# The opening of a graph-attention kernel put in another order on four engines

## The diff under test

On SyncE the first adjacency and the x of units 1 and 2 go out earlier, and the x of units 4 and 5 to 7 are loaded apart. The two attention vectors get a semaphore each. W1's low half is made half on VectorE, half on GpSimd (`split_w1`), and later. `first_scales` works on four columns in place of eight. Unit 0's z is transposed graph by graph as it is ready. `first_h_high` writes the high half from PSUM before it updates PSUM in place for the low half. `first_pair` interleaves the first two column tiles: their high-half terms, a transpose of unit 1's probabilities, and then their low-half terms. Several operations of units 0 to 4 change place on VectorE, ScalarE and GpSimd, and some of GpSimd's wait for VectorE's progress.

```diff
     def start():
+        load_adj(0)
         load_x(0, 1, x_in[0])
-        load_adj(0)
         sp.wait_ge(x_in[0], 16)
...
         load_adj(1)
+        load_x(2, 1, x_in[2])
         sp.wait_ge(adj_landed, 16)
         load_adj(2)
-        load_x(2, 1, x_in[2])
-        sp.wait_ge(adj_second_in, 16)
-        load_adj(3)
         first = 0
...
             first += count
+        spread_sj(2)
+        load_x(3, 1, x_in[3])
+        sp.wait_ge(adj_second_in, 16)
+        load_adj(3)
         store_mask(0)
...
         store_mask(2)
-        load_x(3, 1, x_in[3])
-        spread_sj(2)
         for tile, src in ((c1_rows, beta1), (b2_rows, b2), (g1_rows, g1)):
...
     def first_step():
-        spread_sj(3)
+        sp.wait_ge(adj_landed, 32)
+        load_adj(4)
+        load_x(4, 1, x_in[4])
+        store_mask(3)
         for tile, src in ((g2_rows, g2), (beta2_rows, beta2)):
             sp.dma_start(tile[:, :, :], rows_of(src)).then_inc(rows_late, 16)
+        spread_sj(3)
         for tile, src in ((wi_rows, attn_w[1:L, 0:D]), (wj_rows, attn_w[1:L, D:2 * D])):
             sp.dma_start(tile[:, 1:L, :], src.rearrange("(o l) d -> o l d", o=1)
-                         .broadcast_to([P, L - 1, D])).then_inc(x_in[4], 16)
-        load_x(4, 4, x_in[4])
-        sp.wait_ge(adj_landed, 32)
-        load_adj(4)
+                         .broadcast_to([P, L - 1, D])).then_inc(x_in[5], 16)
         store_z(1)
         load_zt(1)
-        store_mask(3)
+        load_x(5, 3, x_in[5])
         store_z(2)
...
     def split_w1():
-        pool.wait_ge(sj_blocks_done, 1)
+        pool.wait_ge(leaky_done, 3)
         pool.wait_ge(w1_hi_done, 1)
-        pool.tensor_tensor(w1_lo[:, :, :], w1_raw[:, :, :], w1_hi[:, :, :].bitcast(F32), ALU.subtract
-                           ).then_inc(w1_split, 1)
+        pool.tensor_tensor(w1_lo[:, :, T:F], w1_raw[:, :, T:F], w1_hi[:, :, T:F].bitcast(F32), ALU.subtract
+                           ).then_inc(w1_split[1], 1)
     def split_w2():
-        pool.wait_ge(ht_lo_done, 1)
         pool.wait_ge(w2_hi_done, 1)
...
+    def first_scales(e):
+
+        pool.wait_ge(moments1_done, G * e + G)
+        need(pool, z1_done, G * e)
+        inverse_deviations(moments1[:, :, 1], moments1[:, :, 0], scratch[:, :, 0:G], minus_half[:, 0:G],
+                           norm_step, 4 * e)
+
+    def shift_rows(first, count):
+
+        part = slice(first, first + count)
+        pool.tensor_tensor(c1_rows[:, part, :], c1_rows[:, part, :], b2_rows[:, part, :], ALU.add
+                           ).then_inc(c1_done, 1)
+
     def normalise3(u):
...
         compare(2)
+        first_scales(0)
+        compare(3)
+        pool.wait_ge(rows_in, 16 * N_ROWS)
+        pool.wait_ge(x_lo_done, 2)
+        shift_rows(0, 1)
+        scale_residual(0)
         split_w1()
-        scales(0, close=False)
-        compare(3)
     def first_step():
         split_w2()
-        pool.wait_ge(rows_in, 16 * N_ROWS)
-        pool.tensor_tensor(c1_rows[:, :, :], c1_rows[:, :, :], b2_rows[:, :, :], ALU.add).then_inc(c1_done, 1)
-        scale_residual(0)
-        scales(1, close=False)
+        first_scales(1)
+        pool.wait_ge(x_lo_done, 3)
         shift_residual(0)
         scale_residual(1)
-        scales(2, close=False)
+        pool.wait_ge(leaky_done, 4)
+        shift_residual(1)
+        first_scales(2)
         compare(4)
-        shift_residual(1)
+        pool.wait_ge(sj_blocks_done, 3)
+        shift_rows(1, L - 1)
         pool.wait_ge(rows_late, 32)
...
         for k in range(KD):
+            act.activation(ht_hi[:, :, :].rearrange("p (b k) i -> p k b i", k=KD)[:, k],
+                           ps_mix[:, k, :].rearrange("p (b i) -> p b i", b=G), ACT.Identity,
+                           bias=col(beta1_cols, 0, k), scale=col(g1_cols, 0, k)
+                           ).then_inc((first_h_hi, ht_hi_done)[k], 1)
+        act.wait_ge(first_h_hi, 1)
+        act.wait_ge(ht_hi_done, 1)
+        for k in range(KD):
             act.activation(ps_mix[:, k, :], ps_mix[:, k, :], ACT.Identity, bias=col(beta1_cols, 0, k),
                            scale=col(g1_cols, 0, k)).then_inc(ht_step, 1)
-
-        act.wait_ge(ht_step, KD)
-        act.activation(ht_hi[:, :, :].rearrange("p (b k) i -> p k b i", k=KD),
-                       ps_mix[:, :, :].rearrange("p k (b i) -> p k b i", b=G), ACT.Copy).then_inc(ht_hi_done, 1)
...
     def start():
-        for tile, src in ((wj_rows, attn_w[0:1, D:2 * D]), (wi_rows, attn_w[0:1, 0:D])):
+        for tile, src, landed in ((wj_rows, attn_w[0:1, D:2 * D], attn_in[0]),
+                                  (wi_rows, attn_w[0:1, 0:D], attn_in[1])):
             act.dma_start(tile[:, 0:1, :], src.rearrange("(o l) d -> o l d", o=1).broadcast_to([P, 1, D])
-                          ).then_inc(attn_in, 16)
+                          ).then_inc(landed, 16)
         act.dma_start(bias_attn[:, :], attn_b.rearrange("(o l) -> o l", o=1).broadcast_to([P, L])
...
         act.wait_ge(x_in[0], 16)
+        x_high(0)
         act.dma_start(w1_raw[:, :, :], W1[0, :, :].rearrange("(k p) f -> p k f", p=P)).then_inc(w1_in, 16)
-        x_high(0)
         softmax_numerators(0)
...
         normalise1(0)
-        softmax_numerators(1)
         act.wait_ge(cols_done, 1)
         first_h_high()
+        softmax_numerators(1)
         pt_high(1)
...
                 x_high(2)
-            if c == 2:
+            if c == 3:
+                normalise1(1)
+            if c == 4:
                 pt_high(2)
-            if c == 5:
-                normalise1(1)
         softmax_numerators(3)
         act.wait_ge(x_in[3], 16)
+        h_high(1)
         x_high(3)
-        h_high(1)
+        pt_high(3)
         normalise1(2)
-        pt_high(3)
         load_table(ACT.Gelu)
...
+    def split_w1():
+
+        dve.wait_ge(w1_hi_done, 1)
+        dve.tensor_tensor(w1_lo[:, :, 0:T], w1_raw[:, :, 0:T], w1_hi[:, :, 0:T].bitcast(F32), ALU.subtract
+                          ).then_inc(w1_split[0], 1)
+
     def first_h_low():
+        dve.wait_ge(first_h_hi, 1)
         dve.wait_ge(ht_hi_done, 1)
+        dve.wait_ge(ht_step, KD)
         dve.tensor_tensor(ht_lo[:, :, :].rearrange("p (b k) i -> p k b i", k=KD),
...
         dve.wait_ge(sj_zeroed, 1)
-        dve.wait_ge(ident_done, 2)
-        dve.wait_ge(attn_in, 32)
+        dve.wait_ge(attn_in[0], 16)
         source_dots(0, 0)
+        dve.wait_ge(attn_in[1], 16)
         own_dots(0, G)
...
         x_low(0)
-        source_dots(1, 0)
-        own_dots(1, G)
-        own_scores(1, G)
+        source_dots(2, -2 * G)
         invert_sums(0)
         pt_low(0)
-        source_dots(2, 0)
+        source_dots(1, G)
+        own_dots(1, 2 * G)
+        own_scores(1, 2 * G)
         add_mix(0, 0)
+        statistics1(0, 0)
         add_mix(0, 1)
-        statistics1(0)
+        statistics1(0, 1)
         aggregate1(0)
+        split_w1()
         masked_scores(1)
...
         own_scores(2, G)
+        x_low(1)
+        first_h_low()
         masked_scores(2)
         leaky_minimum(2)
-        x_low(1)
         invert_sums(1)
-        first_h_low()
         pt_low(1)
-        source_dots(3, 0)
     def first_step():
-        act_low(0, 0)
         add_mix(1, 0)
         add_mix(1, 1)
-        act_low(0, 1)
         statistics1(1)
         aggregate1(1)
+        act_low(0, 0)
+        source_dots(3, 0)
+        act_low(0, 1)
         act_low(0, 2)
+        x_low(2)
         invert_sums(2)
+        act_low(0, 3)
+        dve.wait_ge(mask_stored, 48)
+        z_blocks(1)
+        act_low(0, 4)
         pt_low(2)
-        act_low(0, 3)
+        act_low(0, 5)
         own_dots(3, G)
         own_scores(3, G)
-        act_low(0, 4)
-        x_low(2)
-        act_low(0, 5)
-        dve.wait_ge(mask_stored, 48)
-        z_blocks(1)
+        masked_scores(3)
         act_low(0, 6)
-        masked_scores(3)
         leaky_minimum(3)
...
         aggregate1(2)
-        own_dots(4)
         h_low(1)
-        source_dots(4)
-        own_scores(4)
-        z_blocks(2)
         x_low(3)
...
         pt_low(3)
+        z_blocks(2)
+        own_dots(4)
+        source_dots(4)
+        own_scores(4)
...
     def transpose_first_z():
-        pe.wait_ge(z1_done, G)
-
         pe.wait_ge(res1_done, G)
-        for k in range(KD):
-            for b in range(G):
+        for b in range(G):
+            pe.wait_ge(z1_done, b + 1)
+            for k in range(KD):
                 last = pe.transpose(ps_mix[:, k, b * N:(b + 1) * N], z1[:, b * D + k * P:b * D + (k + 1) * P],
...
         def moving(tile, k):
...
-        if isinstance(u, int) and u == 0 and c == 0:
-            pe.wait_ge(w1_split, 1)
+        if isinstance(u, int) and u == 0 and c == KF // 2:
+            pe.wait_ge(w1_split[1], 1)
         if first_of is not None and c % (KF // 2) == 0:
...
         last.then_inc(hid_mm, 1)
+
+    def first_pair():
+
```

(52 more changed lines are left out.)

## The computation

```python
for l in range(3):
    si, sj = x @ attn_w[l, :256], x @ attn_w[l, 256:]
    scores = si[:, :, None] + sj[:, None, :] + attn_b[l]
    scores = where(scores >= 0, scores, 0.2 * scores)
    attn = softmax(where(mask, scores, -inf))          # mask: adjacency or diagonal
    h = layernorm(x + attn @ x, g1[l], beta1[l])
    ff = gelu(h @ W1[l] + b1[l]) @ W2[l] + b2[l]       # 256 -> 1024 -> 256
    x = layernorm(h + ff, g2[l], beta2[l])
return layernorm(x_input + x)
```

## The kernel as it stood

| what | before |
|---|---|
| median of 3 runs | 1250.31 us (1250.12 to 1251.18) |
| the profiled execution | 1251.87 us, span 1250.0 us |
| PE busy | 1189.7 us (95%) |
| DVE busy | 1067.4 us (85%) |
| ACT busy | 1074.8 us (86%) |
| POOL busy | 807.0 us (65%) |
| mean granted clock of TensorE | 0.988 |

### Profiler output for the unedited kernel

The page is one execution under the profiler, slowest core; times in us unless marked ns, Lnnn a source line. Parts: engine busy times, 40 slices in busy tenths (PEclk is TensorE's granted clock), DMA queues, the critical chain, the costliest instruction groups (busy, mean ns, idle before and its releaser), DMA issues.

```text
span 1250.0 us, 27384 instructions
## 1 busy us (share of the span) xinstructions
PE 1189.7 (95%) x7697; PEld 1071.7 (86%) x7697; DVE 1067.4 (85%) x2970; ACT 1074.8 (86%) x1918; POOL 807.0 (65%) x657
## 2 busy tenths in 40 slices
PE   1789999999999999999999999999999999999994
PEld 1579998998999898899989989998998898888984
DVE  6988988888898879888888888888899999999655
ACT  3659999999999989999999999998999888988861
POOL 6546777777645534654565455354588878887986
PEclk9889999999999999999999999999999999999997
DMA  6446333223222253222232222243333333333221
GB/s 213 142 123 212 126 127 119 85 92 106 65 68 71 91 161 136 91 95 86 85 101 68 70 74 61 68 154 108 96 103 109 100 112 101 107 101 114 100 86 51
DMA packets 120016, 130.72 MB, mean 105 GB/s; under 512 B 13928, under 2 KB 98188, under 8 KB 119948
## 3 DMA queue, kind: packets, MB, share of 16 engines
q1 hardware_dynamic: 118204, 127.55, 32.4%
q10 hardware_dynamic: 1744, 2.36, 0.6%
HBM read 83.51 MB, written 46.37 MB: 104 GB/s over the span
## 4 chain that ended last, share of the span: by engine, by line
PE 68%; DMA 7%; POOL 7%; issue 6%; DVE 5%; ACT 3%; SPq 2%; POOLq 0%; DVEq 0%; ACTq 0%
PE ps_hid L1331 21%; PE ps_hid L1335 11%; PE ps_mlp L1352 11%; PE ps_mlp L1357 10%; PE ps_mlp L1353 10%; PE ps_mix L1262 4%; DMA blocked<-masks 3%; DMA sj_parts<-sj_blocks 3%; POOL w_raw L622 2%; POOL scratch L598 1%; SPq L415 1%; DVE dot_junk L906 1%; PE ps_scores L1284 1%; DVE neg_scores L961 1%; DVE stats L1016 1%
## 5 line engine op out<-in xcount | busy, mean ns | idle before, releaser
L1352 PE MATMUL ps_mlp<-w_hi,act_hi 128*128 128x256 f32 x1536 | 373.2, 283 | 0.0
L1353 PE MATMUL ps_mlp<-w_lo,act_hi 128*128 128x256 f32 x1536 | 368.9, 279 | 0.0
L1059 DVE TENSOR_TENSOR act_lo<-ps_hid,act_hi 128x512 fp32r<-128x512 f32 x384 | 262.4, 683 | 115.5 <-ACT act_hi L809 113.8
L806 ACT ACTIVATE ps_hid<-ps_hid,cols 128x512 f32<-128x512 f32 x384 | 253.8, 661 | 68.2 <-PE ps_hid L1335 42.8
L1353 PEld LDWEIGHTS ps_mlp<-w_lo,act_hi 128*128 128x128 f32 x1536 | 289.5, 188 | 2.2
L1352 PEld LDWEIGHTS ps_mlp<-w_hi,act_hi 128*128 128x128 f32 x1536 | 289.2, 188 | 2.1
L1331 PE MATMUL ps_hid<-ht_hi,w_hi 128*128 128x512 f32 x768 | 246.0, 402 | 9.5 <-DVE act_lo L1059 7.5
L320 POOL TENSOR_TENSOR X<-X,g_rows 128x1024 f32 (+1 forms) x46 | 115.8, 2516 | 215.6 <-ACT X L758 215.6
L1335 PE MATMUL ps_hid<-ht_lo,w_hi 128*128 128x512 f32 x768 | 243.8, 399 | 1.2 <-DVE ht_lo L1051 1.2
L1331 PE MATMUL ps_hid<-ht_hi,w_lo 128*128 128x512 f32 x768 | 243.4, 399 | 0.0
L809 ACT ACTIVATE act_hi<-ps_hid 128x512 fp32r<-128x512 f32 x384 | 229.7, 598 | 12.1
(11 more groups left out here) (86 smaller groups left out, 1904.9 us busy)
## 6 DMA issues: line engine op xcount, KB each, us to landing
z_parts<-res SPq DMA_DIRECT2D x47, 512.0 KB, 2.6
zt_raw<-z_parts SPq DMA_DIRECT2D x188, 128.0 KB, 3.0
sj_rows<-sj_parts SPq DMA_DIRECT2D x46, 256.0 KB, 5.3
blocked<-masks SPq DMA_DIRECT2D x32, 256.0 KB, 5.7
w_raw<-in_x_dram SPq DMA_DIRECT2D x15, 512.0 KB, 5.9
out_dram<-w_raw SPq DMA_DIRECT2D x15, 512.0 KB, 3.2
w_raw<-in_L_gnn_W_dram SPq DMA_DIRECT2D x4, 1024.0 KB, 10.5
X<-in_x_dram SPq DMA_DIRECT2D x4, 1024.0 KB, 7.0
```

The source lines that it names most:

```text
L806: act.activation(ps_hid[c % 3][:, :], ps_hid[c % 3][:, :], ACT.Gelu, bias=col(b1_cols, u, c)).then_inc(gelu_done, 1)
L1059: dve.tensor_tensor(act_lo[:, c, :], ps_hid[c % 3][:, :], act_hi[:, c, :].bitcast(F32), ALU.subtract).then_inc(act_lo_done, 1)
L1352: pe.matmul(dst, act_hi[:, c, tok], w2_hi[:, c, :], start=(c == 0), stop=False)
L1353: pe.matmul(dst, act_hi[:, c, tok], w2_lo[:, c, :], start=False, stop=False)
```

## Measured

Run time went down by 0.79%.

| what | after | before, same chip |
|---|---|---|
| median | 1240.56 us (1240.22 to 1241.16, 4 runs) | 1250.46 us (1250.12 to 1251.18, 4 runs) |
| ratio of the two | 0.9921, 95% interval 0.9903 to 0.9938 | |
| profiled execution | 1241.16 us, span 1239.4 us | 1251.87 us, span 1250.0 us |
| PE busy | 1183.8 us (96%) | 1189.7 us (95%) |
| DVE busy | 1056.8 us (85%) | 1067.4 us (85%) |

The change saved 9.9 us. VectorE does the same instructions as before and half of the W1 split besides, yet it was busy 10.6 us less. Over the whole kernel the dots with `wj_rows` took 8.0 us less, a 128x4 step of the scores (`neg_si`) 3.4 and the low halves of x 2.8; the masked scores took 2.4 us more and the W1 half 1.2. What was saved is time in which instructions had stood open and waited.

What follows compares the result with a forecast made beforehand. TensorE was taken as starved by VectorE, GpSimd and ScalarE in the opening and full after about 100 us, so early savings reach the end. 5 + 7 + 1 = 13 us gave 1237.5 us, between 1231.5 and 1243.5.

Steps and rivals of the forecast that it cites:

- 5 us from an earlier start of TensorE: Opening: shorter road from the moments to the first product, near 31 instead of 36.23, 5 us earlier.
- 7 us of its idle time: TensorE's idle time of 5.7 us in 40 to 60 and 4.4 in 80 to 100: 7 of these 10 us gone.
- 1 us of clock: TensorE's clock, 0.90 in 40 to 60 us and 0.83 in 80 to 100: 1 us gained.
- kept until the first low half at 43 us: Unit 3's dots moved behind unit 1's mix and statistics: first low half near 43, keeping the 5 us, not adding.
- the scales were to bring 2.2: Before z: W1 split moved behind, four columns; scales take 2 us, where eight-column ones held z until 29.42.
- Lateness of that x: Slower case, chance 0.03: unit 2's x lands late beside W1, gates chain GpSimd behind VectorE, gains eaten, 1253 us.
- The rest of the way, put at about 4 us: From z to the first product, 6.8 us before: about 4 with transposes following z and high half from PSUM.

## Review

### Why the prediction was right, and which of its steps was not

The kernel went from 1250.46 to 1240.56 us (ratio 0.9921, 0.9903 to 0.9938); 1237.5 us had been forecast, between 1231.5 and 1243.5. The sum was 5 us from an earlier start of TensorE, 7 us of its idle time and 1 us of clock. The total holds; the first term does not. With 0.75 us in place of 5 from the first and 9.8 in place of 8 from the others, the total came as near as it did partly by luck.

**The main cause: VectorE no longer waits for GpSimd.** In the kernel before, VectorE's four dot products of unit 3 ran beside three long two-input operations of GpSimd. Its timeline, both engines:

```profile
38.17 4.57 POOL L574 TENSOR_TENSOR w_lo<-w_raw,w_hi 128x2048 fp32r<-128x2048 f32 x1 [5.67 <-DVE ht_lo L1042]
...
42.69 2.04 POOL L680 TENSOR_TENSOR c_rows<-c_rows,b_rows 128x768 f32<-128x768 f32 x1
...
42.95 2.06 DVE L906 SCALAR_TENSOR_TENSOR dot_junk<-X,wj_rows 128x256 f32<-128x256 f32 x1
...
44.69 2.52 POOL L650 TENSOR_TENSOR X<-z,g_rows 128x1024 f32<-128x1024 f32 x1
...
44.94 2.55 DVE L906 SCALAR_TENSOR_TENSOR dot_junk<-X,wj_rows 128x256 f32<-128x256 f32 x1
...
47.43 0.41 DVE L906 SCALAR_TENSOR_TENSOR dot_junk<-X,wj_rows 128x256 f32<-128x256 f32 x1
```

The first dot ran from 38.60 for 4.42 us. Add starts and lengths: GpSimd's operations end at 42.74, 44.73 and 47.21, the dots at 43.02, 45.01 and 47.49, each 0.28 us later. A dot takes 0.41 us when it is alone, as the last one shows. One slips in between two operations of GpSimd, and the next waits for the whole of the following one. The profile shows this as a long instruction, not as idle time.

The dots, which waited 7.8 us in all, were not the only ones. Behind the first low half a 128x4 step of the scores and a low half of x each stood open twice beside GpSimd's sums and products. Here is the first time; in the kernel after the two take 0.23 and 1.2 us:

```profile
55.50 2.54 POOL L657 TENSOR_TENSOR X<-X,c_rows 128x1024 f32<-128x1024 f32 x1
...
55.87 2.20 DVE L938 TENSOR_SCALAR neg_si<-si_raw,bias_attn 128x4 f32<-128x4 f32 x1
...
58.28 2.38 POOL L650 TENSOR_TENSOR X<-z,g_rows 128x1024 f32<-128x1024 f32 x1 [0.24 <-ACT z L758]
...
58.59 3.15 DVE L986 TENSOR_TENSOR x_lo<-X,x_hi 128x1024 fp32r<-128x1024 f32 x1
```

These four waited 6.8 us more. In the kernel after 2.7 us of such waits are left up to unit 1's second product, 2.4 of them in a place that is new. Over all eight kernels that were measured, the fewer such waits, the earlier that product: 0.4 us of waits and 84.26 us at one end, 14.6 and 96.82 (the kernel before) at the other. Only the kernel with the new start and the old order falls out of line, with 12.7 us of waits and the product at 91.85.

The Trainium skill (SBUF — State Buffer, Who interferes with whom) says that a VectorE instruction with two inputs in SBUF contends with a GpSimd instruction that reads SBUF, and that whoever is first keeps the other out until it ends. The trace agrees: 4.42 us for 0.41. It says too that a VectorE instruction with at most one input in SBUF, outside its two-port modes, does not contend; beside the W2 split of the kernel after, the low half that subtracts from PSUM took 0.66 us, the same as elsewhere.

Holding back GpSimd's W2 split behind these dots, one wait and nothing else, brought the kernel before to 0.9918 of its time (0.9895 to 0.9942), as much as the whole change. Putting the dots back in front of unit 1's mix in the kernel after left 0.9967 (0.9955 to 0.9980), so more than half of the gain went. The change removes the wait by moving the dots behind work that reads PSUM, and guards the new order with gates on GpSimd: without three of them the ratio was 0.9983 (0.9973 to 0.9993), for then two of unit 4's dots took 2.6 us each.

**The step that failed: 5 us earlier at the first product, kept until the first low half at 43 us.** The first product came at 33.19 us for 36.23, 3.0 us earlier, and the first low half at 47.27 for 48.02, 0.75 us earlier. Of the 5 us the scales were to bring 2.2 (z at about 27.2 for 29.42), and brought none, z started at 29.44: VectorE waited 1.79 us for unit 2's x, the moments came later, and the scales' first operation took 1.11 us beside VectorE's own W1 half. Lateness of that x had been named as the risk, and with the W1 half it took just this part. The rest of the way, put at about 4 us, took 3.75 in place of 6.81, as forecast. What was left was lost to a collision that the change made: unit 2's masked scores took 3.49 us beside GpSimd's product of z and g1 for unit 0, and behind them ScalarE did unit 2's exponentials and loaded gelu's table, and VectorE did unit 1's mix and statistics ahead of the first low half. With that product made small (4 of 256 columns) the scores took 1.18 us and the first low half came at 44.68. The sum had priced collisions that were taken away and looked for none that were added.

**The step that was too small: 7 us of idle time and 1 us of clock behind the first low half.** From there to the second product of unit 1 the kernel before needed 48.80 us (48.02 to 96.82) and the kernel after 39.00 (47.27 to 86.27), so 9.8 us in place of 8. Of these, 9.2 us arise before unit 3's mix (84.35 us before, 74.36 after), where the four waits of 6.8 us are gone. A part is only moved over from the first term: unit 1's mix and statistics, 3.4 us of VectorE's time, stand behind the first low half in the kernel before and ahead of it in the kernel after.

The clock alone gave back more than 1 us. From 60 to 80 us it was 0.85 before (first line below) and is 1.00 after. In the kernel before TensorE idled 4.46 us in front of unit 3's mix and then ran at half clock, 1.2 GHz; the other lines are that mix and two stretches behind it (length, busy times, clock):

```profile
60.00:80.00 20.00, 19.19 (x127) 17.51 (x125) 16.67 (x42) 12.65 (x24) 9.65 (x11) 0.85 0.45 144
...
84.35 0.58 PE L1262 MATMUL ps_mix<-x_hi,pt_hi 128*128 128x256 f32 x1 [4.46 <-DVE pt_lo L992]
...
84.35:89.60 5.25, 5.25 (x18) 4.71 (x19) 5.21 (x12) 1.06 (x1) 1.50 (x1) 0.50 0.32 65
90.40:96.80 6.40, 6.40 (x29) 5.15 (x28) 4.55 (x16) 5.67 (x10) 1.44 (x3) 1.00 1.05 297
```

In the kernel with the new start and the old order of the first step, the same mix came after 0.21 us of idle time, and the way from it to the second product took 10.28 us in place of 12.47: an idle wait of 4.46 us had cost 2.2 us more after it was over. In the kernel after this way is at full clock too, yet it took 11.91 us: TensorE waited 1.45 us on it, for two low halves of step 1, so that most of the 2.2 us went into new waits.

**What the shorter road is worth.** With the new start but the old order behind unit 0's gelu, the first product was as early as in the kernel after, and the first low half at 49.08 us, later than before. That kernel still took 0.9967 of the time (0.9947 to 0.9987); its trace puts the gain behind the first low half, with the earlier return of unit 1's z, GpSimd's later sum for unit 1 and the clock, all of which that kernel had. How it divides between them was not tried.

**What stays open.** The gains don't add: holding the W2 split alone gave what everything gave. From unit 1's second product to the end of the profiled spans several kernels gave back some of their lead: 1.5 us with the held split, 1.3 with the small product, 1.2 with the new first step and the old start, 2.5 without the three gates. With the held split and the small product 1.2 and 0.9 us of it are idle time of TensorE within the next 1100 us (5.5 and 5.2 us for 4.3); why it differs, no run shows, and the executions of the kernel with the held split alone lie 5.0 us apart.

### What to carry to other kernels

When one instruction is many times longer than its like, look at what GpSimd runs beside it before counting the engine as full: a VectorE operation on two SBUF inputs beside a long two-input GpSimd operation is a wait that shows as work. Put GpSimd's long operations where VectorE reads PSUM or has one input (unit 1's statistics took 1.40 us beside the W2 split, as elsewhere), and hold them there with a wait. Not every instruction with one tensor as its input is free of it, as the next section shows. Before adding early work to a chain, look for the new pair that it makes. Price an idle gap of TensorE with the half-clock stretch behind it.

### What the runs showed of the hardware that had not been expected

Gates that only delay GpSimd were worth most of the gain: without three of them, which were taken out together, 0.9983 in place of 0.9921. Even a VectorE instruction of 128x4 elements, 0.23 us alone and with one tensor and one column as its inputs, took 2.20 us beside GpSimd's sum. The waiting goes both ways, for GpSimd's operation on 128x4 elements took 1.11 us (the next one 0.23) while VectorE subtracted two SBUF tensors. When both engines have work, they take turns by whole instructions: one dot of 0.41 us per GpSimd operation of 2 to 4.6 us.
